# Third cross attention: row maxima subtracted on VectorE behind finding them, in place of GpSimd

### What does this kernel compute?

```python
x = x + jnp.tanh(g_xattn[2]) * _L2_xattn_ref(_layernorm(x, axis=-1), ctx_1024, ctx_1024, ...)

def _L2_xattn_ref(q, v, k, Wq, bq, Wk, bk, Wv, bv, Wo, bo, mask):
    ...
    logits = jnp.einsum('bhqd,bhkd->bhqk', qh, kh) * scale      # 16 heads of depth 8
    if mask:
        nd, ns = (logits.shape[-2], logits.shape[-1])
        i = jnp.arange(nd)[:, None]
        j = jnp.arange(ns)[None, :]
        b = (i >= j - ns + nd).astype(logits.dtype)
        logits = logits * b - NEG * (1.0 - b)
    attn = jax.nn.softmax(logits, axis=-1)
    out = jnp.einsum('bhqk,bhkd->bhqd', attn, vh)
    out = out.transpose(0, 2, 1, 3).reshape(q.shape[0], -1, D)
    return out @ Wo + bo
```

### What was edited?

In L2 the GpSimd loop over tiles does not run (`range(0 if late else NTL)`). VectorE does the same two subtractions itself, in a new function `lower`, which it calls behind each group of four maxima; it waits for the last maximum of the group, and for the turned small tile of two tiles before. L0 is as it was.

```diff
--- before.py
+++ after.py
@@ -291,7 +291,7 @@
                     pool.dma_start(half, m.empty[:, :, 0:D].broadcast_to([P, NT, D])).then_inc(done, 16)
                     m.back[k] += 1
 
-            for t in range(NTL):
+            for t in range(0 if late else NTL):
                 if t == 2 * TB:
                     for key in c["clear"]:
                         clear(key)
@@ -615,6 +615,19 @@
                         last = nc.vector.tensor_tensor_reduce(Z[:, t % NZ, h], psS[:, j, (g % 3) * S2:(g % 3) * S2 + S2], add, 1.0, LOW,
                                                               ALU.add, ALU.max, mx[:, t % 2, h:h + 1])
                     last.then_inc(s_done, 1)
+                    if late:
+                        lower(t, g)
+
+            def lower(t, g):
+                h = slice(HG * g, HG * g + HG)
+                top = mx[:, t % 2, h].unsqueeze(2)
+                dve.wait_ge(s_done, 4 * t + g + 1)
+                nc.vector.tensor_tensor(Z[:, t % NZ, h, 0:KM_], Z[:, t % NZ, h, 0:KM_], top.broadcast_to([P, HG, KM_]), ALU.subtract
+                                        ).then_inc(z_ready, 1)
+                if g == 0 and t >= 2:
+                    dve.wait_ge(t_full, slot[("z", t - 2, 4)] + 1)
+                nc.vector.tensor_tensor(Zr[:, t % 2, g].rearrange("p (h k) -> p h k", k=KR), Z[:, t % NZ, h, KM_:S2],
+                                        top.broadcast_to([P, HG, KR]), ALU.subtract).then_inc(z_ready, 1)
 
             def divide(t):
                 dve.wait_ge(back_full, t + 1)
```

### What does the profiler show before the change?

The page is one execution under the profiler, slowest core; times in us unless marked ns, Lnnn a source line. Parts: engine busy times, 40 slices in busy tenths (PEclk is TensorE's granted clock), DMA queues, the critical chain, the costliest instruction groups (busy, mean ns, idle before and its releaser), DMA issues. The chain is left out here.

```text
span 1420.0 us, 26533 instructions
## 1 busy us (share of the span) xinstructions
PE 1137.5 (80%) x8710; PEld 779.3 (55%) x8710; DVE 697.3 (49%) x3353; ACT 615.3 (43%) x1535; POOL 443.3 (31%) x636
## 2 busy tenths in 40 slices
PE   5998876399989999989988877687585999962683
PEld 3676744187844666653434754687462544441573
DVE  3564547133368777534552453111755788855002
ACT  3444444133269766524213231333362666741453
POOL 1674414333306544400001417344011000007343
PEclk8999987599999999989996875799576899985797
DMA  7499130222059930013530011464235222141343
GB/s 204 125 281 237 38 104 33 66 77 86 17 103 137 170 80 2 1 51 62 120 74 2 2 60 58 134 173 128 53 105 141 54 71 63 29 135 33 103 119 94
DMA packets 150262, 128.54 MB, mean 91 GB/s; under 512 B 13193, under 2 KB 126745, under 8 KB 150136
## 3 DMA queue, kind: packets, MB, share of 16 engines
q1 hardware_dynamic: 135256, 107.67, 31.7%
q0 software_dynamic: 7824, 15.47, 3.9%
q10 hardware_dynamic: 7056, 3.81, 1.0%
HBM read 88.91 MB, written 40.85 MB: 91 GB/s over the span
## 5 line engine op out<-in xcount | busy, mean ns | idle before, releaser
L304 POOL TENSOR_TENSOR L_Z<-L_Z,L_mx 128x512 f32<-128x512 f32 x84 | 88.7, 1056 | 272.9 <-DVE L_mx L615 272.9
L3059 DVE CUSTOM_DVE_ANT_0 L3s_masked<-L3s_psS,L3s_trilw 128x512 f32<-128x512 f32 (+3 forms) x256 | 109.1, 487 | 34.1 <-PE L3s_psS L2958 33.6
L863 ACT ACTIVATE L_Z<-L_Z,L_nmx 128x154 f32<-128x154 f32 x256 | 105.2, 414 | 42.0 <-DVE L_nmx L913 41.9
L3030 ACT ACTIVATE L3s_E<-L3s_psT 128x512 f32<-128x512 f32 (+1 forms) x192 | 87.7, 530 | 48.5 <-PE L3s_psT L2971 48.3
L732 POOL TENSOR_TENSOR L_Z<-L_Z,L_rin 128x488 f32<-128x488 f32 x64 | 64.2, 1003 | 109.8 <-DVE L_rin L921 109.8
L615 DVE CUSTOM_DVE_ANT_0 L_Z<-L_psS,L_Z 128x154 f32<-128x154 f32 x256 | 63.5, 314 | 56.9 <-PE L_psS L352 51.1
L774 PE MATMUL L_psS<-L1k_G,L_xnT 128*128 128x462 f32 x192 | 82.4, 525 | 2.8 <-DVE L_nmx L913 1.4
L913 DVE CUSTOM_DVE_ANT_0 L_Z<-L_psS,L_mask 128x154 f32<-128x154 f32 x256 | 67.6, 313 | 11.2 <-PE L_psS L774 10.7
L513 ACT ACTIVATE L_E<-L_psT 128x512 f32<-128x512 f32 x84 | 46.2, 596 | 56.1 <-PE L_psT L365 56.1
L2958 PE MATMUL L3s_psS<-L3s_KS,L3s_QS 72*128 72x512 bf16 (+3 forms) x256 | 55.2, 333 | 12.9 <-PEq L2944 10.0
L2189 DVE TENSOR_TENSOR L0f_h<-L0f_h,L0f_psB 128x384 f32<-128x384 f32 (+1 forms) x64 | 31.2, 488 | 67.0 <-PE L0f_psB L2151 63.3
(11 more groups left out here) (543 smaller groups left out, 2883.7 us busy)
## 6 DMA issues: line engine op xcount, KB each, us to landing
L_Z<-in_fside_Bx16xSxS SPq DMA_DIRECT2D x16, 1232.0 KB, 9.3
L2f_w<-in_L_ffn_W SPq DMA_DIRECT2D x39, 256.0 KB, 2.7
slotsL<-empty SPq DMA_DIRECT2D x1, 8320.5 KB, 68.1
L1m_cb<-comb_rows SPq DMA_DIRECT2D x8, 1024.0 KB, 10.1
L3f_w<-in_L_ffn_fc_w SPq DMA_DIRECT2D x32, 256.0 KB, 3.9
L0f_w<-in_L_ffn_W SPq DMA_DIRECT2D x24, 256.0 KB, 4.5
q_parts<-L3s_parts SPq DMA_DIRECT2D x12, 384.0 KB, 5.1
L3s_QS<-q_parts SPq DMA_DIRECT2D x16, 288.0 KB
```

The costliest lines, as they stand in the source:

```text
L304: nc.gpsimd.tensor_tensor(Z[:, t % NZ, h, 0:KM_], Z[:, t % NZ, h, 0:KM_], top.broadcast_to([P, HG, KM_]), ALU.subtract).then_inc(z_ready, 1)
L863: last = nc.scalar.activation(Z[:, t % 2, h], Z[:, t % 2, h], ACT.Exp, scale=-1.0, bias=nmx[:, t % 2, h:h + 1], accum_out=sums[:, t % 2, h ...
L3030: nc.scalar.activation(E[:, g.par, h, EO[group[0]]:EO[group[0]] + wd], psT[:, k, 0:wd], ACT.Exp).then_inc(t_free, 1)
L3059: last = nc.vector.tensor_tensor_reduce(masked[:, k, at:at + wd], psS[:, k, at:at + wd], trilw[:, S - wd:S], 1.0, LOW, ALU.add, ALU.max, m ...
```

### What were the times without the change?

| | before |
|---|---|
| median of 3 runs, us | 1421.93 |
| profiled execution, us | 1421.95 |
| its span, us | 1420.0 |
| PE busy, us (share) | 1137.5 (80%) |
| DVE busy, us (share) | 697.3 (49%) |
| ACT busy, us (share) | 615.3 (43%) |
| POOL busy, us (share) | 443.3 (31%) |
| mean granted TensorE clock | 0.864 |

### What was predicted before the run?

The prediction took TensorE and VectorE handing score tiles to each other as the bound. Tile delays of 7.3 us, less at most 0.8 us given back by GpSimd's waits, were put at +6.3 us: 1428.2 us, range 1423.5 to 1432.5 us.

### Did it help?

Run time went up by 0.84%.

The changed kernel is slower: 1433.73 us in the median against 1421.01 us for the kernel before (12 runs each), a ratio of 1.0084 with a 95% interval of 1.0058 to 1.0109, which is about 12 us. One run of the twelve was disturbed and is left out of the ratio. The prediction was 1428.2 us, with a range that ended at 1432.5 us. In the experiments the kernel before was measured 29 times, with a median of 1423.04 us; against that the changed kernel is 10.7 us slower.

A forecast was written before the change was run, and what follows sets the result against it.

The forecast's parts named there:

- What bounds the stage: Third cross attention: TensorE and VectorE handing score tiles to each other set the order; GpSimd's 20.9 us of subtractions mostly hidden.
- The price of a group: VectorE, two subtractions behind each four maxima: 0.66 us, 0.18 us and 0.1 us of waiting, 0.94 us; 19 us in all.
- Tile by tile: TensorE's added waits: first and second tile 1.9 us each, third hidden, fourth 1.5 plus about 1 us, fifth about 1 us.
- GpSimd's few binding waits: Third cross attention: no longer waiting for GpSimd's subtractions was to give back at most 0.8 us.
- a way to a smaller loss: TensorE's clock granted higher in the stretched stage, or output projections absorbing delays: +3 us, 1425 us; within 0.3% had chance 0.25.
- Stages behind simply start later: After the third cross attention: later stages only shift in time, adding no loss or gain of their own.

### Why was the prediction too low?

The main cause of the slowdown is that VectorE's two subtractions stand in front of the next group's maxima and of the division, on which TensorE waits. In addition TensorE, waiting longer, ran at half clock for longer, and this second part is what the prediction left out. The stage (the tiles of the third cross attention) went from 66.9 to 81.5 us. In it TensorE's idle time grew by 7.3 us, and its busy time, for the same matmuls, by 7.2 us, at a granted clock of 0.73 in place of 0.83. A second trace of each kernel gave 66.6 and 79.4 us, with 6.9 us more idle and 5.9 us more busy time. With TensorE's waits filled by useless transposes in both kernels, the granted clock in the stage was nearly alike (0.85 and 0.87) and the stage took 66.0 and 73.7 us. So the waits alone are 7.7 us, and what remains for the clock is 6.9 us in the first pair of traces and 5.1 us in the second. In the median times the clock's part is smaller, 2 to 4 us, and uncertain by about 4 us: the change cost 10.7 to 12.7 us without the filling (by which runs of the kernel before are taken) and 8.45 us with it.

- **What bounds the stage**, TensorE and VectorE handing tiles to each other: right. With the same subtractions moved behind the third group's maxima and the division, the kernel took 1424.03 us against 1423.04 us of before, though VectorE did the same 19 us of added work.
- **The price of a group, put at 0.94 us**: right. The large subtraction took 0.69 us, the small one 0.26 us, and a group put 0.9 us on VectorE (the first tile's wait grew by 1.81 us for two groups).
- **Tile by tile, put at 1.9, 1.9, 0, 2.5 and 1.0 us, 7.3 us of waits**: nearly right in sum, with one tile wrong. From the first to the fifth tile TensorE's waits for VectorE grew by 1.8, 1.6, 0, 2.4 and 2.2 us, 8.0 us in all. The fifth tile, which was to hide the delay of its last scores, waited 1.34 us for them, since TensorE came to it at full clock; in the second trace, where TensorE came to it at half clock, it waited 0.23 us.
- **GpSimd's few binding waits would give back 0.8 us**: not seen beyond 0.3 us. In the kernel before TensorE waited for GpSimd once in the stage, for 0.34 us. In the changed kernel with filled waits it waited the same 0.34 us at that place, for ScalarE. The prediction's own subtraction, 7.3 less 0.8, is moreover 6.5 and not the 6.3 us that it used.
- **The granted clock was left out of the sum: this is the step that failed.** The prediction took it only as a way to a smaller loss (a clock granted higher in the stretched version). The runs showed the other sign. In the changed kernel the granted clock was 0.50 from 775 to 791 us, where the kernel before was back at 1.00 from 782 us; the eight transposes behind the second tile's last scores took 1.97 us in place of 1.09. The first output projection ran at half clock from its first product on, so that it ended 7.1 us behind the start of the turned outputs in place of 4.6 us. Filling the waits of the changed kernel brought the clock back to 0.99 from 782 us on and took 7.8 us off the stage, with VectorE's work and order unchanged, and 6.1 us off the median.
- **Stages behind simply start later**: right. In the second pair of traces they took 577.9 us after and 577.5 us before.

On how the clock behaved: in the changed kernel TensorE idled for 2.96 us within the stretch at 0.50 and the clock stayed there for 5 us more, while in the kernel with filled waits it was at 0.99 from 782 us on. The page "TensorE: Matmul & The Clock Gate" of the Trainium skill, section "What's actually happening", has the half clock as the default state, which activity releases; these traces agree.

### What carries over to other kernels?

When work moves to an engine that is half idle, ask in front of which signal it will stand: the same 19 us of vector work cost 11 to 13 us of the kernel's time behind each group, and nothing measurable when it stood behind the signals that TensorE was waiting for. When TensorE waits longer in a stage where its clock already falls to half, add a term for the clock, taken from its rows at either level, and don't count on it to help. Here it was 5 to 7 us in the traces of the stage beside 7.7 us of waits; one kernel does not show that the two are near in size elsewhere.

### What did the hardware show that was not expected?

In one run GpSimd subtracted as in the kernel before and VectorE did two further subtractions of the same sizes behind each group of maxima. A subtraction of two SBUF operands on VectorE and one on GpSimd did not run side by side. GpSimd's large one began 0.05 us behind VectorE's and took 1.55 us in place of 1.04, as if it began when the 0.69 us of VectorE's were over, and VectorE's next one of 104 elements took 1.10 us in place of 0.26 and ended 0.11 us behind GpSimd's. The maxima, with one operand in PSUM, kept their 0.31 us beside GpSimd. The page "SBUF — State Buffer" of the Trainium skill says under "Who interferes with whom" that a VectorE instruction with two SBUF inputs contends with a GpSimd instruction that reads SBUF, and it calls the contention for their shared ports an exclusive lock; these rows agree. Done on both engines, the work made the kernel slower (1444.1 us) than on VectorE alone (1433.73 us).

And useless transposes in TensorE's waits of the first two tiles made the kernel before a little faster, 1419.17 against 1423.04 us (ratio 0.9974, 0.9952 to 0.9996), of which 0.9 us are seen in the stage; the rest of that difference is not explained by these traces.
